# A graph network in seven stages: the order of work inside a tick of the first three stages

### Which function is being tuned?

```python
def _gconv(x, W, W_loop, b, edge_src, edge_dst, edge_weight):
    support = x @ W
    msg = support[edge_src] * edge_weight[:, None]
    agg = jax.ops.segment_sum(msg, edge_dst, num_segments=N_NODES)
    return agg + x @ W_loop + b

def _L0_gnn_ref(x, W1, W1_loop, b1, W2, W2_loop, b2, edge_weight, edge_src, edge_dst):
    h = jax.nn.relu(_gconv(x, W1, W1_loop, b1, edge_src, edge_dst, edge_weight))
    h = jax.nn.relu(_gconv(h, W2, W2_loop, b2, edge_src, edge_dst, edge_weight))
    return (x + h) * 0.5
...
x = _layernorm(x + _L0_gnn_ref(...))
x = _layernorm(x + _L1_gnn_ref(...))   # attention over the edges
x = _layernorm(x + _L2_gnn_ref(...))   # sum of neighbours, two dense layers
x = _layernorm(x + _L3_gnn_ref(...))   # two mean aggregations
```

### What was edited?

In stage A the PE counts last in its tick and takes the one-hots of the tick before (the last ones are counted in `carry`); ScalarE scales the group that is four ticks old before it copies the turned h, and takes the root one tick earlier; VectorE refines the root (Newton) ahead of the one-hots. In stages B and C the PE turns the weighed source rows first in its tick, and VectorE scans earlier: right after `x2_made` in B, first of all in C; in B the rest of VectorE's tick is put in another order. No piece of work is added or removed.

```diff
--- before.py
+++ after.py
@@ -946,16 +946,18 @@
                         pe.wait_ge(*sg["half"].of(old))
                     times(pe, 6 + st.s2, (h_c[:, st.s2], w["L0_gnn_W2_loop"][:, :]))\
                         .then_inc(sg["loop2_done"].sem, 1)
-                if counting:
-                    count(at(0))
                 if st := at(1):
                     pe.wait_ge(*sg["h_rows"].of(st))
                     if old := st.back(1):
                         pe.wait_ge(*sg["h_cols"].of(old))
                     turn(pe, 4, h[:, st.s2]).then_inc(sg["h_turned"].sem, 1)
+                if counting and (st := at(1)):
+                    count(st)
 
             def carry():
 
+                last = C // HOT - 1
+                count(Step(last, last % DEPTH, last // DEPTH, NG))
                 pe.wait_ge(s_places, 2)
                 pe.matmul(psum[5][0:NG, 0:1], later[:, :], hist_sum, start=True, stop=True).then_inc(s_before, 1)
 
@@ -969,6 +971,11 @@
             pe.wait_ge(s_phase, 2)
 
             def phase_b(at):
+                if st := at(1):
+                    pe.wait_ge(*sb_["weighted"].of(st))
+                    if old := st.back(1):
+                        pe.wait_ge(*sb_["scanned"].of(old))
+                    turn(pe, 1, xw[:, st.s2]).then_inc(sb_["src_turned"].sem, 1)
                 if st := at(2):
                     pe.wait_ge(*sb_["scanned"].of(st))
                     pe.wait_ge(*sb_["own_cols"].of(st))
@@ -986,11 +993,6 @@
                     if old := st.back(1):
                         pe.wait_ge(*sb_["mlp_hidden"].of(old))
                     times_cols(pe, 2, x2_c[:, st.s2], w["L2_gnn_W1"][:, :]).then_inc(sb_["mlp1_done"].sem, 1)
-                if st := at(1):
-                    pe.wait_ge(*sb_["weighted"].of(st))
-                    if old := st.back(1):
-                        pe.wait_ge(*sb_["scanned"].of(old))
-                    turn(pe, 1, xw[:, st.s2]).then_inc(sb_["src_turned"].sem, 1)
                 if st := at(2):
                     pe.wait_ge(*sb_["x2_made"].of(st))
                     if old := st.back(1):
@@ -1012,6 +1014,11 @@
             pe.wait_ge(s_phase, 3)
 
             def phase_c(at):
+                if st := at(1):
+                    pe.wait_ge(*sc["weighted"].of(st))
+                    if old := st.back(2):
+                        pe.wait_ge(*sc["scanned"].of(old))
+                    turn(pe, 2 + st.s2, xw[:, st.s2]).then_inc(sc["src_turned"].sem, 1)
                 if st := at(2):
                     pe.wait_ge(*sc["scanned"].of(st))
                     pe.wait_ge(*sc["own_cols"].of(st))
@@ -1024,10 +1031,6 @@
                     if old := st.back(2):
                         pe.wait_ge(*sc["e_cols"].of(old))
                     times_cols(pe, 4 + st.s2, ea_c[:, st.s2], w["L1_gnn_We"][:, :]).then_inc(sc["e_done"].sem, 1)
-                    pe.wait_ge(*sc["weighted"].of(st))
-                    if old := st.back(2):
-                        pe.wait_ge(*sc["scanned"].of(old))
-                    turn(pe, 2 + st.s2, xw[:, st.s2]).then_inc(sc["src_turned"].sem, 1)
                 if st := at(0):
                     pe.wait_ge(*sc["edge_in"].of(st))
                     if old := st.back(1):
@@ -1152,8 +1155,6 @@
             act.wait_ge(s_pool_const, 8)
 
             def phase_a(at, _):
-                if st := at(4):
-                    ln_root(act, sg, 1, st)
                 if st := at(1):
                     act.wait_ge(*sg["loop1_done"].of(st))
                     if old := st.back(2):
@@ -1172,17 +1173,18 @@
 
                     act.activation(half[:, st.s2], rows_of(6 + st.s2), ACT.Relu, scale=0.5)\
                         .then_inc(sg["half"].sem, 1)
+                if st := at(4):
+                    if old := st.back(2):
+                        act.wait_ge(*sg["x1_stored"].of(old))
+                    ln_apply_act(act, sg, 1, st, y1[:, st.s2], x1[:, st.s2])
+                if st := at(3):
+                    ln_root(act, sg, 1, st)
                 if st := at(1):
                     act.wait_ge(*sg["h_turned"].of(st))
                     if old := st.back(2):
                         act.wait_ge(*sg["loop2_done"].of(old))
                     act.activation(h_c[0:D, st.s2], psum[4][0:D, :], ACT.Copy)\
                         .then_inc(sg["h_cols"].sem, 1)
-                if st := at(4):
-                    if old := st.back(2):
-                        act.wait_ge(*sg["x1_stored"].of(old))
-                    ln_apply_act(act, sg, 1, st, y1[:, st.s2], x1[:, st.s2])
-
             def store_places():
 
                 act.wait_ge(s_places, PLACES_ALL)
@@ -1557,8 +1559,6 @@
                 last.then_inc(s_hot, 1)
 
             def phase_a(at, counting):
-                if counting:
-                    one_hots(at(0))
                 if st := at(4):
                     _, mv, sc = ln_tiles[0]
                     d = sg["ln1_dve"]
@@ -1571,6 +1571,8 @@
                     dve.scalar_tensor_tensor(spread[:, bass.ds(st.g, 1), :].rearrange("p g t -> p (g t)"), t1, 1.0, r,
                                              ALU.mult, ALU.mult).then_inc(d.sem, 1)
                     ln_newton(dve, sg, 1, st, 3)
+                if counting:
+                    one_hots(at(0))
                 if st := at(2):
                     mix(sg, st, nodes[:, st.s], half, y1, "ln1_act")
                     dve.wait_ge(*sg["y1"].of(st))
@@ -1650,33 +1652,20 @@
                     dve.tensor_tensor(x2[:, st.s], x1[:, st.s],
                                       spread_r[1][:, bass.ds(st.g, 1), :].rearrange("p g t -> p (g t)").unsqueeze(2)
                                       .to_broadcast([P, T, D]), ALU.mult).then_inc(sb_["x2_made"].sem, 1)
-                if st := norm:
-                    ln_newton(dve, sb_, 2, st, 0)
-                if st := at(4):
-                    dve.wait_ge(*sb_["mlp2_done"].of(st))
-                    if old := st.back(2):
-                        dve.wait_ge(*sb_["ln2_act"].of(old))
-                    dve.tensor_tensor(y2[:, st.s2], rows_of(4), x2[:, st.s], ALU.add).then_inc(sb_["y2"].sem, 1)
-                if st := norm:
-                    ln_newton(dve, sb_, 2, st, 1)
                 if st := at(1):
                     dve.wait_ge(*sb_["src_turned"].of(st))
                     dve.wait_ge(*sb_["flags_in"].of(st))
                     old = st.back(2)
                     scan(sb_, st, "scanned", seg, s2, psum[1][0:D, :], False, old and sb_["conv_done"].of(old))
                 if st := norm:
-                    ln_newton(dve, sb_, 2, st, 2)
-                if st := at(4):
-                    dve.wait_ge(*sb_["y2"].of(st))
-                    ln_stats(dve, sb_, 2, st, y2[:, st.s2])
-                if st := norm:
-                    ln_newton(dve, sb_, 2, st, 3)
-                if st := at(4):
-                    ln_aggr(dve, sb_, 2, st)
+                    ln_newton(dve, sb_, 2, st, 0)
                 if st := at(0):
                     q = sb_["ids_made"]
                     dve.wait_ge(*sb_["meta_in"].of(st))
                     weigh(sb_, st, src_rows[:, st.s, :, X_PART], xw)
+                if st := norm:
+                    ln_newton(dve, sb_, 2, st, 1)
+                if st := at(0):
                     if old := st.back(DEPTH):
                         dve.wait_ge(*sb_["ids_stored"].of(old))
 
@@ -1684,6 +1673,19 @@
                     dve.tensor_copy(srcs[:, st.s, :, 0:2], spots).then_inc(q.sem, 1)
                     dve.tensor_scalar(srcs[:, st.s, :, 2:4], spots[:, :, 1:2].to_broadcast([P, T, 2]),
                                       float(EP), None, ALU.min).then_inc(q.sem, 1)
+                if st := norm:
+                    ln_newton(dve, sb_, 2, st, 2)
+                if st := at(4):
+                    dve.wait_ge(*sb_["mlp2_done"].of(st))
+                    if old := st.back(2):
+                        dve.wait_ge(*sb_["ln2_act"].of(old))
+                    dve.tensor_tensor(y2[:, st.s2], rows_of(4), x2[:, st.s], ALU.add).then_inc(sb_["y2"].sem, 1)
+                if st := norm:
+                    ln_newton(dve, sb_, 2, st, 3)
+                if st := at(4):
+                    dve.wait_ge(*sb_["y2"].of(st))
+                    ln_stats(dve, sb_, 2, st, y2[:, st.s2])
+                    ln_aggr(dve, sb_, 2, st)
 
             ticks(dve, NG, 5, phase_b)
 
@@ -1694,6 +1696,11 @@
             dve.wait_ge(s_phase, 3)
 
             def phase_c(at):
+                if st := at(1):
+                    dve.wait_ge(*sc["src_turned"].of(st))
+                    dve.wait_ge(*sc["flags_in"].of(st))
+                    old = st.back(2)
+                    scan(sc, st, "scanned", seg, s2, psum[2 + st.s2][0:D, :], False, old and sc["conv_done"].of(old))
                 if st := at(3):
                     dve.wait_ge(*sc["x_in"].of(st))
                     mix(sc, st, x[:, st.s], half, y1, "ln1_act")
```

(41 more changed lines are left out.)

### What does the profiler show before the change?

The page is one execution under the profiler, slowest core; times in us unless marked ns, Lnnn a source line. Parts: engine busy times, 40 slices in busy tenths (PEclk is TensorE's granted clock), DMA queues, the critical chain, the costliest instruction groups (busy, mean ns, idle before and its releaser), DMA issues.

```text
span 4942.6 us, 95092 instructions
## 1 busy us (share of the span) xinstructions
PE 2777.8 (56%) x15494; PEld 2102.3 (43%) x15494; DVE 3000.1 (61%) x12233; ACT 2270.0 (46%) x6177; POOL 3229.5 (65%) x3161
## 2 busy tenths in 40 slices
PE   0665655778887788878888767774333211111111
PEld 0655555667776666644444345553222211111111
DVE  2545453567776577769999957775555444444443
ACT  0333334756666566656666635444555311111111
POOL 3533334466665777757666477776777677777777
PEclk9777775789999899989999967775555555555555
DMA  3444359678886888865555445555666533333332
GB/s 80 131 111 115 108 121 145 175 193 223 217 219 186 208 235 228 227 174 143 140 142 141 114 118 135 135 132 136 175 175 173 139 83 79 82 81 80 77 72 55
DMA packets 947731, 704.65 MB, mean 143 GB/s; under 512 B 544486, under 2 KB 882348, under 8 KB 947520
## 3 DMA queue, kind: packets, MB, share of 16 engines
q1 hardware_dynamic: 754770, 499.37, 36.5%
q0 software_dynamic: 100352, 146.21, 15.9%
q10 hardware_dynamic: 92526, 58.22, 4.5%
HBM read 457.84 MB, written 273.29 MB: 148 GB/s over the span
## 4 chain that ended last, share of the span: by engine, by line
issue 28%; PE 25%; POOL 16%; DVE 16%; DMA 7%; ACT 5%; DVEq 1%; POOLq 1%; SPq 1%; ACTq 0%
POOL deep_rows L753 11%; PE bank L377 11%; POOL out_dram L759 5%; PE bank L365 5%; PE bank L383 5%; ACT rows L449 4%; DVE cols L1528 3%; PE bank L926 3%; DMA deep_rows<-x_t,srcs 2%; DVE ln_st L391 2%; DMA deep_rows<-in_x_dram 2%; DVE deep_cols L1528 1%; DVE rows L1539 1%; DVE ln_mv L403 1%; DVE hot_lo L1554 1%
## 5 line engine op out<-in xcount | busy, mean ns | idle before, releaser
L365 PE MATMUL bank<-ident,deep_rows 128*96 128x128 f32 x4312 | 758.7, 323 | 1452.0 <-DMA deep_rows<-mean_t,srcs 853.3
L753 POOL DMA_INDIRECT deep_rows<-x_t,srcs x1176 | 1216.2, 1034 | 517.3 <-issue 339.8
L449 ACT ACTIVATE rows<-rows,ln_s 128x96 f32<-128x96 f32 x2352 | 905.5, 456 | 1079.1 <-DVE ln_s L434 1067.5
L365 PEld LDWEIGHTS bank<-ident,deep_rows 128*96 128x96 f32 x4312 | 570.4, 150 | 1541.1 <-DMA deep_rows<-mean_t,srcs 665.9
L1528 DVE TENSOR_TENSOR_SCAN cols<-flag,cols,bank 96x512 f32<-96x512 bf16 x485 | 618.9, 1276 | 876.2 <-PE bank L365 825.8
L753 POOL DMA_INDIRECT deep_rows<-in_x_dram,meta x392 | 395.5, 1009 | 495.1 <-DMA meta<-meta_t 354.7
L377 PE MATMUL bank<-L_gnn_W,cols 96*128 96x96 f32 (+1 forms) x3136 | 568.6, 298 | 259.0 <-DVE cols L1528 133.3
L377 PEld LDWEIGHTS bank<-L_gnn_W,cols 96*128 96x128 f32 (+1 forms) x3136 | 463.8, 206 | 419.1 <-DVE cols L1528 169.6
L377 PE MATMUL bank<-L_gnn_W_loop,cols 97*128 97x96 f32 x3136 | 569.6, 301 | 0.7 <-ACT cols L1179 0.7
L753 POOL DMA_INDIRECT src_rows<-node_t,meta x392 | 399.0, 1018 | 238.5 <-issue 152.0
L753 POOL DMA_INDIRECT deep_rows<-h_t,srcs x392 | 418.4, 1067 | 166.6 <-issue 123.3
(11 more groups left out here) (176 smaller groups left out, 4736.9 us busy)
## 6 DMA issues: line engine op xcount, KB each, us to landing
deep_rows<-x_t SPq DMA_DIRECT2D x490, 192.0 KB
x_t<-rows SPq DMA_DIRECT2D x294, 192.0 KB
h_t<-rows SPq DMA_DIRECT2D x196, 192.0 KB
deep_rows<-x_own SPq DMA_DIRECT2D x196, 192.0 KB
x_t<-rows ACTq DMA_DIRECT2D x196, 192.0 KB
flag<-flags_b SPq DMA_DIRECT2D x294, 96.0 KB
x_own<-deep_rows SPq DMA_DIRECT2D x98, 192.0 KB, 3.6
flag<-flags_f SPq DMA_DIRECT2D x196, 96.0 KB
```

What stands on the lines that cost most here:

```text
L365: last = pe.transpose(order(psum[bank][0:D, :])[:, :, t], rows[:, t, :], ident[:, :])
L449: last = act.activation(result[:, t, :], y[:, t, :], ACT.Identity, bias=sc[:, st.s2, 6, t:t + 1], scale=sc[:, st.s2, 5, t:t + 1])
L753: pool.indirect_dma_start(out=tile, out_offset=None, in_=table, in_offset=bass.IndirectOffsetOnAxis(ap=index, axis=0), bounds_check=table. ...
```

### What were the times without the change?

| what | value |
|---|---|
| time, median of 3 runs | 4931.71 us (4923.04 to 4939.24) |
| the profiled execution: its time, its span | 4944.22 us, 4942.6 us |
| PE busy | 2777.8 us (56%) |
| VectorE (DVE) busy | 3000.1 us (61%) |
| ScalarE (ACT) busy | 2270.0 us (46%) |
| GpSimd (POOL) busy | 3229.5 us (65%) |
| mean granted clock of the PE | 0.744 |

### What did the forecast say?

The prediction took the busiest engine, VectorE or PE, to bound the first stage's counting part and GpSimd the second and third: 4932 - 245 - 40, about 4647 us, stated as 4655, between 4585 and 4760.

### Did it help?

Change in run time: -4.8%.

The changed kernel takes 4697.21 us (median; 4685.12 to 4700.18) against 4930.73 us: a ratio of 0.952, 95% interval 0.950 to 0.954. The profiled execution's span is 4695.1 us, 247.5 us less than before. The forecast was 4655 us, between 4585 and 4760.

What follows compares the result with a forecast made beforehand.

Steps and rivals of the forecast that it cites:

- 6.3 us a tick and 245 us less: Counting part of the first stage, 56 ticks: cutting the circle saves 4.4 us a tick, leaving the busiest engine plus hand-overs.
- allowance for hand-overs: Counting part: time added to the busiest engine's work, VectorE or PE, within the estimated 6.3 us a tick.
- the scaling is free of the copy: Counting part: ScalarE's scaling no longer follows the copy, running while VectorE makes one-hots; no separate size within the 245 us.
- The other 42 ticks of A: First stage, ticks beside the store of the places: claimed to keep their time.
- 40 us less: Second stage: turning first lets scan and PE products run side by side, 0.4 us a tick, 98 times.
- GpSimd's floor: Second stage: gathers of 1.01 us plus 0.30 us of issue each make 5.25 us a tick against 5.88.
- already at GpSimd's floor, so nothing: Third stage: 72 gathers of 1.07 us and 0.30 us fill 98 of 100 us, so no gain.
- The strongest way to a slower kernel: Scan waits for turn, one us lost on 196 ticks; low PE clock leaves 45 gained: about 5080 us, slower 0.04.

### Why the prediction held in the sum and failed in stage C

**The main cause.** Before the change, in the counting part of stage A, one circle ran through VectorE, the PE and ScalarE in each tick: one-hots, count, turn of h, copy, scaling, mix, statistics, next one-hots. Moving the count alone (last on the PE, with the one-hots of the tick before), and nothing else, brought the kernel from 4944 to 4775 us and the counting part from 566.9 to 397.0 us: 170 of the 250 us that the whole change gained there. The rest, 80 us, needs Newton ahead of the one-hots: with Newton alone put back behind them the counting part took 396.0 us instead of 316.5, and VectorE idled 1.61 us per tick for a scaling that the one-hots had covered. These two parts give the whole: with only ScalarE's order put back (the scaling behind the copy of the turned h again) the counting part took 316.6 us.

**Stage A: 6.3 us a tick and 245 us less were forecast.** Measured: 316.5 us over 55 ticks, 5.75 us each, against 10.3 before, 250 us less. The mechanism was right: the circle was cut, and VectorE's own work set the tick (89 us of 100 busy). That the size was hit so nearly is in part luck. The forecast took the tick before from one pair of counts, 10.71 us apart, where the mean was 10.3; and its allowance for hand-overs made the tick after 6.3 instead of 5.75 us. With the mean tick its sum would have been about 225 us. One step gave ScalarE's new order a share, "the scaling is free of the copy": put back, it changed nothing beside the moved count and Newton first. Without the moved count it may matter: with the count alone put back, the counting part took 373.5 us and not 567. By the code that is because the mix then no longer waits for the copy behind the count, which stretches the circle over two ticks; no run made ScalarE's order or Newton first alone. The parts are cuts through the same circle, and so do not add up: undoing the count cost 57 us, making it alone gave 170.

**A higher granted clock came with it.** Over the counting part the granted clock was 0.76 before and 0.95 after, and a count's median fell from 418 to 273 ns. Of the two levels, 1.2 and 2.4 GHz, the counts ran mostly at the lower one before, where the PE had idled over 3 us ahead of each series of counts, and mostly at the upper one after. The Trainium skill, page "TensorE: Matmul & The Clock Gate", section "What's actually happening", states that the default is the lower level and that activity releases the upper one; the trace agrees, with 0.76 where the PE idled ahead of the counts and 0.95 where it hardly did. The clock is not behind the last 80 us: with the count moved alone the mixes waited 82.9 us for the scaling, and that scaling waited for Newton on VectorE, with no PE in between. What the clock gave to the first 170 us no run separates. A series of 14 counts took 3.22 us in the circle before and 1.69 us after, so 1.5 us of the 10.3 us tick were the lower clock in the count, about 84 us over 55 ticks as an estimate. Moving the count took it out of the circle at either clock.

**The other 42 ticks of A were forecast to keep their time**: 298.8 us against 307.6 from the last count to stage B, so nearly.

**Stage B: 40 us less were forecast**, because the scan would no longer wait for the PE's turn and GpSimd would then be the limit. 35.5 us were measured, and the scan's wait for the turn fell from 66.5 to 3.7 us in all. VectorE's weighing now waits for the gathers instead, 64.1 us against 8.6 before, which fits GpSimd as the limit; the tick came to 5.6 us, not to the 5.25 us that the forecast gave as GpSimd's floor (it counted on 0.4 us a tick, and got 0.36). The six kernels with B's new order took 582.0 to 589.5 us there, the two with the old one 625.0 and 619.1. Which of B's three moves (turn, scan, the rest of VectorE's order) gave it, no run separates.

**Stage C: no change was forecast; it took 37.7 us more.** The failed step is "already at GpSimd's floor, so nothing". It took a stretch in which the gathers and the 0.30 us between them filled 98 of 100 us for a floor that nothing could raise or lower. Both halves of that were wrong. First, the floor holds only while the loop through the other engines stays shorter, and the change made that loop longer: with the scan first GpSimd waited 67.6 us for its lists of sources and for VectorE's weighing. With the scan alone put back to its old place, and the turn left first, it waited 9.8 us, stage C took 550.4 us instead of 622.6 and the kernel 4618.5 us. Second, the floor itself could fall: in that kernel the same gathers took 1024 ns each instead of 1068 (18 us over the stage), and the gaps put down to issue came to 107.6 us instead of 121.8. Stage C was 35 us shorter than before the change, and most of it is these two. So the turn first on the PE is a gain in C, and the scan first on VectorE is a loss of 72 us on top.

The four orders of stage C, each from its own trace: turn late, scan late 584.9 us; turn first, scan late 550.4; turn first, scan first 622.6; turn late, scan first 1292.3. The last one shows the loop in the open, 13.17 us a tick: turn, scan, Newton, scaling, copy of the own rows, convolution, and then the next turn on the PE. The scan stands in front of Newton, and ScalarE's tick in C begins with the scaling that waits for Newton, so a late turn holds ScalarE and through it the PE. With the turn first the chain needs two ticks; one turn of it, followed in the timeline, took 10.8 us. That this chain, and not the weighing that VectorE does last, sets the 6.1 us tick of the changed stage is argued from the timeline and not settled by a run of its own; at 5.4 us a tick it leaves 0.65 us open. The Trainium skill, page "Perfetto Trace Analysis", section "Tensor Engine Instruction (MATMUL, LD_WEIGHTS)", states that VectorE and ScalarE are strictly first in, first out; the trace agrees, with ScalarE idle 9.20 us at the head of its tick and nothing behind the scaling started before it. In B the same scan did no harm: there ScalarE scales last in its tick, behind the copy of the own rows. That contrast is read from the code; no run swapped it.

The strongest way to a slower kernel had been named as the scan waiting each tick for a turn that waits for VectorE's last weighing, one us lost on 196 ticks. It came about in part: in C only, about 0.4 us a tick over the kernel before, and with ScalarE in the loop. The forecast total, 4655 us, missed the 4697 us by 42 us, nearly the 38 us of stage C; smaller misses on either side cancel.

### What carries over to other kernels?

In a software pipeline of several engines look for the circle that closes inside one tick, and cut it by taking one piece a tick later; count the parts of such a change together, since two cuts through one circle don't add up. Before moving a piece to the head of an in-order engine's tick, ask who stands behind it and who waits for those: the piece's wait becomes theirs. An engine that is 98% filled by busy time and issue is a limit only at the durations seen and only in the order seen; look at the loop that the new order makes through the other engines too.

### What did the runs show of the hardware?

The same gather (192 KB in four calls, the same list) took a mean of 1068 ns in stage C before, 1028 after and 1024 with the scan put back. The median is 997 ns in all of them, so a part of the gathers is longer: of 392 calls 111 took over 1050 ns before, 50 after and 41 with the scan put back. How full the stage is does not explain it: over all calls the mean was 1067 and 1082 ns in the two kernels with turn and scan late, and 1020 to 1027 ns in the six others, among them the one with turn late and scan first, at 13.2 us a tick. VectorE's mix ran beside the long ones for a larger share than beside all (26% of their time against 9% before, 32% against 10% with the scan put back), so what VectorE does meanwhile is a suspect; what lengthens them was not tested. VectorE's one-hots too were slower where the kernel was denser: 279 ns before and 302 ns after for the low half, 268 and 286 ns for the high half, in the counting part. The cause of that was not tested either; over 14 one-hots it is about 0.3 us of each 5.75 us tick.
